# Deformable sampling in a convolution and mixture-of-experts network: the picked group alternates between matmul picks and gathers, and the four-block table is copied within memory

**Trace summary.** The page is one execution under the profiler, slowest core; times in us unless marked ns, Lnnn a source line. Parts: engine busy times, 40 slices in busy tenths (PEclk is TensorE's granted clock), DMA queues, the critical chain, the costliest instruction groups (busy, mean ns, idle before and its releaser), DMA issues.

```text
span 3011.3 us, 70459 instructions
## 1 busy us (share of the span) xinstructions
PE 2310.5 (77%) x21314; PEld 1755.0 (58%) x21314; DVE 2063.8 (69%) x3755; ACT 888.6 (30%) x1404; POOL 1247.0 (41%) x1158
## 2 busy tenths in 40 slices
PE   3656596388768976997698859885989598949977
PEld 2333242275756675666566756674767477647765
DVE  6999507654696659766876686667766776767755
ACT  1333004214223421442143214431343133423222
POOL 0000002167535643564366425542665265524561
PEclk9878797589989988999799979997999799979989
DMA  4100110322411231123222231213221322141220
GB/s 110 42 28 28 46 56 1 116 56 60 136 44 50 53 114 57 48 62 95 75 55 54 75 96 48 57 52 115 52 58 51 121 56 51 46 129 43 52 59 14
DMA packets 142471, 192.68 MB, mean 64 GB/s; under 512 B 39392, under 2 KB 107342, under 8 KB 139838
## 3 DMA queue, kind: packets, MB, share of 16 engines
q0 software_dynamic: 42960, 99.63, 12.9%
q1 hardware_dynamic: 89696, 83.38, 8.5%
q10 hardware_dynamic: 9278, 3.81, 0.7%
HBM read 122.80 MB, written 63.93 MB: 62 GB/s over the span
## 4 chain that ended last, share of the span: by engine, by line
PE 54%; DVE 20%; issue 13%; SPq 4%; ACT 4%; DMA 2%; POOLq 2%; POOL 1%; DVEq 1%; ACTq 0%
PE psum L690 14%; PE psum L707 14%; PE psum L584 7%; PE psum L568 5%; PE psum L530 4%; SPq L383 4%; PE psum L671 3%; PE psum L593 2%; DMA block_table<-arena 2%; ACT arena L877 1%; DVE arena L1319 1%; PE psum L549 1%; ACT arena L882 1%; PE psum L660 1%; DVE arena L1393 1%
## 5 line engine op out<-in xcount | busy, mean ns | idle before, releaser
L437 POOL DMA_INDIRECT arena<-corner_table,arena x1011 | 1074.6, 1063 | 428.8 <-issue 413.6
L1393 DVE TENSOR_TENSOR arena<-arena 128x1152 f32<-128x1152 f32 x448 | 581.9, 1354 | 99.6 <-POOLq L422 49.3
L707 PE MATMUL psum<-arena 128*128 128x128 f16 x9216 | 552.7, 223 | 94.3 <-issue 56.0
L690 PE MATMUL psum<-ident,arena 128*128 128x128 f32 x4608 | 578.2, 280 | 39.2 <-DVE arena L1393 37.5
L707 PEld LDWEIGHTS psum<-arena 128*128 128x128 f16 x9216 | 545.2, 100 | 104.0 <-issue 103.4
L690 PEld LDWEIGHTS psum<-ident,arena 128*128 128x128 f32 x4608 | 522.0, 146 | 59.7 <-issue 59.2
L448 POOL DMA_INDIRECT arena<-block_table,arena x127 | 151.7, 1195 | 800.3 <-issue 800.3
L877 ACT ACTIVATE arena<-psum,biasT,w1scale 128x512 f32<-128x512 f32 x512 | 354.5, 782 | 38.4 <-PE psum L568 37.4
L921 ACT ACTIVATE arena<-psum 128x384 f16<-128x384 f32 x192 | 94.1, 490 | 882.8 <-PE psum L660 882.8
L584 PE MATMUL psum<-arena,w 128*64 128x512 f32 x1024 | 247.9, 605 | 0.0
L1366 DVE TENSOR_SCALAR arena<-arena,pixel 128x1152 f16<-128x1152 f16 x512 | 225.4, 516 | 3.5 <-ACT arena L921 3.5
(11 more groups left out here) (239 smaller groups left out, 2993.5 us busy)
## 6 DMA issues: line engine op xcount, KB each, us to landing
corner_table<-arena SPq DMA_DIRECT2D x64, 448.0 KB
block_table<-arena SPq DMA_DIRECT2D x208, 128.0 KB
arena<-c_dft SPq DMA_DIRECT2D x16, 1024.0 KB, 4.7
arena<-corner_table,arena POOLq DMA_INDIRECT x1011, 3.2
arena<-L_ffn_W ACTq DMA_DIRECT2D x4, 512.0 KB
out_dram<-X SPq DMA_DIRECT2D x8, 256.0 KB, 3.9
block_table<-arena SPq DMA_DIRECT2D x16, 127.0 KB
arena<-block_table,arena POOLq DMA_INDIRECT x127, 3.5
```

What stands on the lines that cost most here:

```text
L437: pool.indirect_dma_start(out=ring[:, slot, k, :], out_offset=None, in_=table_rows_of[parity], in_offset=bass.IndirectOffsetOnAxis(ap=ista ...
L690: mm = nc.tensor.matmul(P_TA[g // 4][:, g % 4 * P:(g % 4 + 1) * P], prod[:, slot, k, :], ident[:, :], start=(k == 0), stop=(k == K - 1), i ...
L707: mm = nc.tensor.matmul(P_PICK[p][:, k * P:(k + 1) * P], onehot[:, i, p * PCOLS + k * P:p * PCOLS + (k + 1) * P], tab16[:, part, g, i, :], ...
L1393: V.tensor_tensor(prod[:, slot].rearrange("p k (q c) -> p (k q) c", q=4), ring[:, place].rearrange("p k (q c) -> p (k q) c", q=4), weights ...
```

**Starting point.**

| what | value |
|---|---|
| time, median of 3 | 3020.82 us (3019.62 to 3021.33) |
| profiled execution, its own time | 3013.02 us |
| its span | 3011.3 us |
| TensorE matmul busy | 2310.5 us (77%) |
| VectorE busy | 2063.8 us (69%) |
| ScalarE busy | 888.6 us (30%) |
| GpSimd busy | 1247.0 us (41%) |
| granted TensorE clock, mean | 0.899 |
| chain that ended last, by engine | TensorE 54%, VectorE 20%, issue 13% |

**Task.**

```python
v = (x @ v_w + v_b).reshape(b, h, w, G, C)              # G = 8 groups of 32 channels
deform = (x @ qd_w + qd_b).reshape(b, h, w, G, K, 2)    # K = 9 taps
scale = (x @ qs_w).reshape(b, h, w, G, K, 1) + dscale
deform = (deform + prior) * sigmoid(scale) * MAX_SCALE
weights = (x @ qw_w + qw_b).reshape(b, h, w, G, K)
# _dcn_sample: bilinear, four corners of each sampled point, zero outside the image
samp = gather(y0, x0) * (wy0 * wx0) + gather(y0, x0 + 1) * (wy0 * wx1) \
     + gather(y0 + 1, x0) * (wy1 * wx0) + gather(y0 + 1, x0 + 1) * (wy1 * wx1)
out = einsum('bhwgkc,bhwgk->bhwgc', samp, weights)
out = out.reshape(b, h, w, G * C) @ out_w + out_b
```

**Change tried.** All eight groups are now computed for and written to `corner_table`, so its rows grow from 448 to 512 KB a tile. In the even tile of each pair the picked group is picked as before; in the odd tile its nine rows are gathered, with no skipping, into a fifteenth slot of the ring, fourth in the order of that tile. The odd tile therefore has no one-hot build, no picks and no row broadcasts. `block_table` is no longer written from the chip in four pieces a tile, but copied from `corner_table` by four transfers from memory to memory, after all the table writes of an image have landed; GpSimd waits for these copies. Two buffers share memory to make room, and the stored indices are 16 bits wide.

```diff
-TABLE_WRITES = 16 * 5
-IDX_COLS = GD * K + GA
+SLOTS = 2 * GD + 1
+EXTRA = 2 * GD
+SEQUENCE = (*range(GD + 3), EXTRA, *range(GD + 3, 2 * GD))
+IDX_COLS = G * K + GA
...
-        vt = [two(GD, 4, GC), two(GD, 4, GC)]
+        shared = two(G * ROW)
+        rows16 = shared[:, 0:PARTS * PCOLS // 2].bitcast(F16).rearrange("p (a n) -> p a n", a=PARTS)
+        vt = [shared.rearrange("p (g q c) -> p g q c", g=G, q=4), two(G, 4, GC)]
...
-        idx = two(2 * T, IDX_COLS, dt=U32)
+        idx = two(2 * T, IDX_COLS, dt=U16)
...
-        ring = two(2 * GD, K, ROW)
+        ring = two(SLOTS, K, ROW)
...
                     sp.dma_start(tables[parity][i], vt[i % VT].rearrange("p g q c -> p (g q c)")).then_inc(p_tab[i % VT], 16)
-                    for r, shift in enumerate(SHIFTS):
-                        first, end = max(0, i * P - shift), min(BASES, (i + 1) * P - shift)
-                        sp.dma_start(block_tables[parity][first:end, :, r, :],
-                                     vt[i % VT][first + shift - i * P:end + shift - i * P, 0:GA].rearrange("p g q c -> p g (q c)")
-                                     ).then_inc(p_tab[i % VT], 16)
+                for n in range(VT):
+                    wait_alone(sp, p_tab[n], 16 * (T // VT) * (b + 1))
+                blocks = tables[parity].rearrange("n p (g r) -> (n p) g r", g=G)
+                for r, shift in enumerate(SHIFTS):
+                    sp.dma_start(block_tables[parity][:, :, r, :], blocks[shift:shift + BASES, GP:GP + GA, :]).then_inc(p_block, 16)
...
             def gathers(b, parity):
-                for s in range(VT):
-                    wait_alone(pool, p_tab[s], TABLE_WRITES * (T // VT) * (b + 1))
+                wait_alone(pool, p_block, 16 * KC * (b + 1))
                 wait_alone(pool, p_mask, b + 1)
...
-                        for d in range(GD):
-                            slot = s * GD + d
+                        for d in range(GD) if s == 0 else (0, 1, 2, GD, *range(3, GD)):
+                            slot = s * GD + d if d < GD else EXTRA
...
                             wait_alone(pool, g_free[slot], use + 1)
+                            if d == GD:
+                                for k in range(K):
+                                    gather(k)
+                                pool.reg_add(due[slot], due[slot], 16 * K)
+                                landed(SEQUENCE[SEQUENCE.index(slot) - LAG])
+                                continue
...
+                    wait_alone(pe, o_cp, 2 * tile0 + 1)
+                    for n, g in enumerate(ORDER):
+                        if g == 0:
+                            project(tile0, 0)
+                        summed(tile, 1, g)
+                        if n < PARTS and not last_pair:
+                            if n == 0:
+                                wait_alone(pe, x_staged, x + 2)
+                            rows_of(x + 1, n)
                     project(tile, 1)
...
-                            if g >= GP:
-                                place = s * GD + g - GP
-                                wait_alone(dve, g_ready[place], pair_of(tile0) + (2 if place >= 2 * GD - LAG else 1))
+                            if g >= GP or s == 1:
+                                place = s * GD + g - GP if g >= GP else EXTRA
+                                wait_alone(dve, g_ready[place], pair_of(tile0) + (2 if place in SEQUENCE[-LAG:] else 1))
                                 V.tensor_tensor(prod[:, slot].rearrange("p k (q c) -> p (k q) c", q=4),
                                                 ring[:, place].rearrange("p k (q c) -> p (k q) c", q=4),
                                                 weights(g * K, K), ALU.mult).then_inc(g_free[place], 1)
+                                if g < GP:
+                                    add_output(tile - 1, 0)
                                 continue
...
-                        if not last:
-                            one_hot(tile + 1)
+                        if s == 1 and not last:
+                            one_hot(pair_of(tile0) + 1)
```

More of the change, by code:

```diff
@@ L32 @@
 U32 = mybir.dt.uint32
+U16 = mybir.dt.uint16
 I32 = mybir.dt.int32
@@ L97, in constants @@
     grid = np.stack([np.tile((p % WW)[:, None], (1, T)), p[:, None] // WW + (P // WW) * np.arange(T)[None, :]], 2)
-    goff = np.tile(np.repeat(np.arange(GD), K)[None, :], (P, 1))
+    goff = np.tile(np.repeat(np.arange(GP, G), K)[None, :], (P, 1))
     pixel = np.arange(T)[None, :] * P + p[:, None]
@@ L102, in constants @@
     parity = ROUND + (home[:, None, :] + (side[None, :, :] < 0)) % 2
-    steps = np.tile(GD * np.array(SHIFTS)[None, :], (P, 1))
+    steps = np.tile(G * np.array(SHIFTS)[None, :], (P, 1))
     earlier = np.tile((np.arange(E)[None, :] < np.arange(E)[:, None]).reshape(1, E * E), (P, 1))
@@ L145, in build @@
         consts = sb("consts", [P, 2])
-        ARENA = 39232
+        ARENA = 39720
         arena = sb("arena", [P, ARENA])
@@ L155, in carve @@
                 size = int(np.prod(shape))
-                size = size if dt is not F16 else -(-size // 2)
+                size = size if dt not in (F16, U16) else -(-size // 2)
                 v = arena[0:parts, at[0]:at[0] + size]
@@ L236, in build @@
         ex, wts, top, den = two(T, E), two(T, E), two(T), two(T)
-        vt = [two(GD, 4, GC), two(GD, 4, GC)]
+        shared = two(G * ROW)
+        rows16 = shared[:, 0:PARTS * PCOLS // 2].bitcast(F16).rearrange("p (a n) -> p a n", a=PARTS)
+        vt = [shared.rearrange("p (g q c) -> p g q c", g=G, q=4), two(G, 4, GC)]
         for buffer in (gt_eq, XX.rearrange("p t c -> p (t c)")):
-            vt.append(buffer[:, 0:GD * ROW].rearrange("p (g q c) -> p g q c", g=GD, q=4))
+            vt.append(buffer[:, 0:G * ROW].rearrange("p (g q c) -> p g q c", g=G, q=4))
         w4 = two(2 * T, S, 4)
-        idx = two(2 * T, IDX_COLS, dt=U32)
+        idx = two(2 * T, IDX_COLS, dt=U16)
         istage = two(2, IDX_COLS, dt=U32)
         idx16 = two(2 * T, GP * K, dt=F16)
-        istage16 = two(2, 2 * 16, dt=F16)
-        ring = two(2 * GD, K, ROW)
+        istage16 = two(2 * 16, dt=F16)
+        ring = two(SLOTS, K, ROW)
         onehot = two(T, PARTS * PCOLS, dt=F16)
-        rows16 = two(PARTS, PCOLS, dt=F16)
         tab16 = two(2, GP, T, ROW, dt=F16)
@@ L288, in build @@
         p_tab = [sem(f"p_tab{n}") for n in range(VT)]
+        p_block = sem("p_block")
         n_link = sem("n_link")
         g_staged = [sem("g_staged0"), sem("g_staged1")]
-        g_landed = [sem(f"g_landed{n}") for n in range(2 * GD)]
-        g_free = [sem(f"g_free{n}") for n in range(2 * GD)]
-        g_ready = [sem(f"g_ready{n}") for n in range(2 * GD)]
+        g_landed = [sem(f"g_landed{n}") for n in range(SLOTS)]
+        g_free = [sem(f"g_free{n}") for n in range(SLOTS)]
+        g_ready = [sem(f"g_ready{n}") for n in range(SLOTS)]
         ring_set, p_cov, p_covsum, p_mask, m_link = sem("ring_set"), sem("p_cov"), sem("p_covsum"), sem("p_mask"), sem("m_link")
-        x_staged = [sem("x_staged0"), sem("x_staged1")]
+        x_staged = sem("x_staged")
         x_rows, x_rowscp, x_onehot, x_picked, x_weighted = (sem("x_rows"), sem("x_rowscp"), sem("x_onehot"),
@@ L348, in build @@
         block_rows_of = [t.rearrange("n g r c -> (n g) (r c)") for t in block_tables]
-        table_rows_of = [t.rearrange("n p (g r) -> (n p g) r", g=GD) for t in tables]
+        table_rows_of = [t.rearrange("n p (g r) -> (n p g) r", g=G) for t in tables]
         LOADS = 2 + 5
@@ L402, in _ @@
             for s in range(VT):
-                sp.wait_ge(p_tab[s], TABLE_WRITES * B * T // VT)
+                sp.wait_ge(p_tab[s], 16 * B * T // VT)
+            sp.wait_ge(p_block, 16 * KC * B)
         @block.gpsimd
@@ L411, in _ @@
             pool.wait_ge(ring_set, 1)
-            due = [pool.alloc_register(f"due{slot}") for slot in range(2 * GD)]
-            for slot in range(2 * GD):
+            due = [pool.alloc_register(f"due{slot}") for slot in range(SLOTS)]
+            for slot in range(SLOTS):
                 pool.reg_mov(due[slot], 16)
                 pool.dma_start(ring[0:1, slot, 0, :], const["c_ident"][0:1]).then_inc(g_landed[slot], 16)
-            for slot in range(2 * GD):
+            for slot in range(SLOTS):
                 pool.wait_ge(g_landed[slot], 16)
@@ L446, in gathers @@
                                 with pool.If((word & 1) == 0):
-                                    n = GD * K + d
+                                    n = G * K + d
                                     pool.indirect_dma_start(
@@ L463, in gathers @@
                                             pool.reg_add(due[slot], due[slot], 16)
-                            landed((slot - LAG) % (2 * GD))
+                            landed(SEQUENCE[SEQUENCE.index(slot) - LAG])
             with pool.Fori(0, B // 2) as pair:
@@ L469, in _ @@
             for lag in range(LAG, 0, -1):
-                landed(2 * GD - lag)
```

(84 more changed lines are left out.)

**Effect.** Slower: a run takes 36.3% more time than it did.

The changed kernel takes 4117.4 us (4114.1 to 4120.7) against 3020.2 us: 1.3635 times the time before, 95% interval 1.3611 to 1.3659. It is 1097 us slower where 196 us faster was forecast.

What follows compares the result with a forecast made beforehand. TensorE was taken to set the pace in the interpolation pairs. 3021 less 256 (TensorE) less 56 (sample stage) plus 112 (GpSimd's gathers) gave 2821 us, rounded to 2825, range 2750 to 2915.

Steps and rivals of the forecast that it cites:

- the price of the copies: Four-block copies after the last table write: 4 MB a batch at 220 GB/s, 18 us, up to twice that, ending before the mask.
- the strongest way to slower: Copies at a fifth of the rate, 90 us, hold each batch's first gathers back 45 us: 3180 us; slower given 0.10.
- The sample stage: Where tables are written: one write a tile in place of five shortens VectorE's waits, 7 us a batch, 56 us in all.
- The gain on TensorE: Interpolation pairs: odd tiles without picks become bound by eight VectorE multiplies, about 11 us; 8 us a pair, 256 us gained.
- GpSimd's cost: Nine more gathers a pair, 12 us against 11 us of slack; one pair a batch waits 11 us, another 3: 112 us lost.

**Why the prediction was wrong.**

**The main cause: each memory-to-memory copy of 991 rows ran on one DMA engine.** In the changed kernel's trace the four copies of an image took about 190 us, at 22 GB/s with a DMA share of 0.07, which is about one engine of 16. The first gathers of the next image stood behind them for 152 us, for 93 us of which no compute engine worked. With each copy of 991 rows cut into 976 and 15 rows, and nothing else changed, the kernel took 2911 us in place of 4117: 1206 us for the number of rows in a transfer. Cut into 986 and 5 rows it took 3370 us, with twice the DMA share and twice the rate. The copies of 991 rows put alone into the kernel before, without the gathers in the odd tile, made it 4019 us.

The Trainium skill, page "DMA: Bandwidth & Descriptors", section "Why a DMA increments its semaphore by 16 and not by 1", states the rule: the transfer runs on the largest number of engines, at most 16, that divides the slowest dimension of both of its sides. The traces here agree: by it 991 rows get one engine, 986 two and 976 sixteen, and the copies' shares were 0.07, 0.15 and, beside GpSimd's gathers, 0.77 (0.95 with them).

**The step that failed** is the price of the copies. The prediction divided 4 MB by 220 GB/s, the rate of the stage that writes the tables, allowed twice the 18 us that came out, and so had the copies end before anything waited for them. They took 190 us, ten times the price, and were waited for. The 220 GB/s was measured in a stage of another shape: 34 of an image's 40 table writes have 128 rows, and a quarter of the bytes in that rate (1.50 of 6.16 MB) were GpSimd's gathers. It belongs to those transfers, not to the chip or the bytes. The prediction did name this as the strongest way to slower, at a fifth of the rate and 3180 us, with a chance of 0.10 for any slowdown, but the rate was a tenth.

**The trace of the kernel before may have held the sign.** The first tile of an image writes its four-block pieces with 128, 127, 96 and 95 rows. In the chain of waits of one image (start us, us; L383 is SyncE's issue of such a piece):

```profile
1408.44 0.55 SPq L383
...
1409.04 0.70 SPq L383
1409.79 5.25 SPq L383
1415.07 0.80 SPq L383
...
1416.54 0.55 SPq L383
1417.13 1.26 SPq L383
1418.43 0.92 SPq L383
1419.39 0.62 SPq L383
```

The first four rows are that tile, the last four the next one, whose pieces have 128 rows each. The issue behind the piece of 127 rows, another prime number, held SyncE's queue for 5.25 us; the pieces of 128 rows that follow took 0.55 to 1.26 us. That the 127 rows were the cause there was not tested.

**The sample stage, where the tables are written: the mechanism was right, the size too small.** With one write a tile in place of five, the prediction counted 56 us. With one write a tile and the four-block table copied within memory put alone into the kernel before, the copies cut into 976 and 15 rows, the kernel took 2923 us against 3014 for the kernel before beside it, a gain of 92 us. VectorE's waits for table writes, 119.5 us before, fell to 3.8 us there.

**The gain on TensorE was far too large.** The prediction counted 8 us in each of 32 pairs, 256 us. The picks did fall by 279 us (552.7 to 273.4 busy). But with the copies cut into 976 and 15 rows and the nine gathers of the odd tile left out, the kernel took 2849 us, 168 us under the 3017 us of the kernel before beside it. Less the 92 us of the sample stage, and if the two halves simply add, about 76 us is what the odd tile without picks is worth before its gathers are paid. The traces of these two kernels show where it stops, in the six images between the first and the last, from the start of the even tile's picks to TensorE's next work after the pair. The first pair of an image went from 39.2 to 31.9 us and the second from 39.7 to 41.2 down to 33.4 to 34.5, near the forecast. The third, which holds the next image's normalization, did not gain: 39.4 before, 39.8 to 41.4 after. Nor did the fourth, beside the mask of needed taps: 71.6 before, 71.6 to 71.9 after. In those two VectorE has 5 to 7 us of other work between the tiles. For the third pair, in the kernel before, VectorE's first normalization instruction and its next multiplies, then TensorE's picks of the odd tile:

```profile
1381.46 0.68 DVE L1134 TENSOR_REDUCE arena<-X 128x8 f32 x1
...
1388.10 3.89 DVE L1393 TENSOR_TENSOR arena<-arena 128x1152 f32<-128x1152 f32 x3
```

```profile
1381.47 8.20 PE L707 MATMUL psum<-arena 128*128 128x128 f16 x144 [1.51 <-issue]
```

And TensorE at that place without the picks (copies of 976 rows, nine gathers left out; L698 are the odd tile's transposes, L681 the projection of the even tile), with the stretch of the first three groups (busy time by engine, then granted clock, DMA share and GB/s):

```profile
1338.64 2.15 PE L698 MATMUL psum<-ident,arena 128*128 128x128 f32 x9 [6.73 <-DVE arena L1402]
...
1340.91 2.13 PE L698 MATMUL psum<-ident,arena 128*128 128x128 f32 x9
...
1343.15 1.81 PE L698 MATMUL psum<-ident,arena 128*128 128x128 f32 x9
...
1345.20 1.95 PE L681 MATMUL psum<-wout,arena 128*128 128x64 f32 x16
1346.98 1.16 PE L698 MATMUL psum<-ident,arena 128*128 128x128 f32 x9
```

```profile
1338.60:1344.50 5.90, 5.86 (x31) 5.76 (x32) 3.70 (x3) 0.98 (x2) 4.56 (x5) 0.50 0.29 51
```

Before, the picks ran while VectorE normalized and cost nothing there. Without them TensorE stood idle for 6.73 us, its granted clock was 0.50 afterwards (the 1.2 GHz level), and three groups of nine transposes took 2.15, 2.13 and 1.81 us, where the next took 1.16. The even tile's projection comes only behind these three groups, so VectorE stood idle for up to 5 us before its last four multiplies. By these rows some 2.6 us of the 5 are the slower transposes (6.09 us for three groups against 3 x 1.16), an estimate that no run tests. Where VectorE sets the pace, work taken from TensorE is not on the path.

**GpSimd's cost: the mechanism was right, the size too large.** The prediction took 112 us for nine more gathers a pair. Leaving them out saved 62 us. The waits it had in mind are there, but smaller: with the gathers the second pair of an image took 35.4 to 40.4 us where it took 33.4 to 34.5 without them, and in the first image the first two pairs took 69 and 68 us in place of 59 and 60. Since the odd tile won only some 76 us, the gathers take nearly all of it back: with the picked group gathered in the odd tile, but the four-block table written from the chip as before, the kernel took 3013 us against 3017, no difference.

In sum, with the copies spread the change is worth 106 us (2911 against 3017), nearly all of it from the sample stage. The prediction had 200, of them 144 from the odd tile (256 less 112).

**What to carry to other kernels.**

Before a transfer is priced by its bytes, look at the number of rows of its outermost dimension: a prime number there put a megabyte on one DMA engine, and cutting 15 rows off each copy took 1206 us out of the kernel. In a profile the sign was a flat DMA share of 0.07 with no compute engine at work, long issues on the DMA queue, and a chain put down to an unknown queue. And price work that moves off the busiest engine stage by stage: here, before the gathers were paid, two of the four pairs of an image gained some 7 us each, and the two in which VectorE had work of its own between the tiles gained nothing.

**What the runs showed of the hardware.**

Copies within memory in 512-byte pieces moved 22 GB/s at a DMA share of 0.07, that of one engine, with 991 rows a copy, and 44 GB/s at 0.15, that of two, with 986. With 976 rows they moved 224 GB/s at a share of 0.77, and with GpSimd's gathers beside them the DMA engines moved 261 at 0.95. With 991 rows a queue's issue of the next copy lasted as long as a copy ran (46.6 us), so the wait showed in SyncE's issues too, not only in the landing.

With TensorE idle for 93 us its granted clock stood at 0.50, the 1.2 GHz level, and the mean over the span fell from 0.899 to 0.757. The lower level also followed short waits: after 6.73 us without work, nine transposes took 2.15 us at a granted clock of 0.50, and 1.16 us some 8 us later. Over the whole kernel the accumulating transposes took 312 ns on average in the changed kernel and 298 ns with the copies cut, 688.8 us busy against 644.0, some 45 us. That this difference is the lower clock after each wait fits those rows, but no run isolates it.
